# The centring of the first norm of an attention block, moved from ScalarE to GpSimd

## What was changed

For the six batches prepared in the loop, the centring of the first norm leaves ScalarE's units 6 and 7 (two tiles each) and goes to GpSimd's units 6, 8, 10 and 12 (one tile each), as a subtraction and a multiplication in one instruction. The modulation of a tile, on GpSimd in units 9, 11, 13 and 14 before, follows one unit behind the centring: 7, 9, 11 and 13. GpSimd no longer makes the negative mean and its product with the reciprocal deviation for the first norm. The semaphore counts follow.

```diff
+            def centre(b, t):
+                n = 2 * b
+                pool.wait_ge(ln_rs, n + 1)
+                nc.gpsimd.tensor_scalar(Xn[:, t, :], X[:, t, :], mv[:, t, 0:1], rs[:, t:t + 1], ALU.subtract, ALU.mult)\
+                    .then_inc(ln_xhat, 1)
...
             def modulate(b, t):
                 if t == 0:
                     pool.wait_ge(modl_loaded, 16 * (b + 1))
-                    pool.wait_ge(ln_xhat, QT * (b + 1))
+                pool.wait_ge(ln_xhat, QT * (b + 1) if b < 2 else QT * b + t + 1)
...
                 if prep:
                     if u == 5:
-                        rstd(2 * (b + 2), (ln_xn, QT * (b + 2)))
+                        rstd(2 * (b + 2))
+                    if u in (6, 8, 10, 12):
+                        if u == 6:
+                            pool.wait_ge(misc_ready, misc(b, "xT1") + 1)
+                        centre(b + 2, (6, 8, 10, 12).index(u))
...
-                    if u in (9, 11, 13, 14):
-                        modulate(b + 2, (9, 11, 13, 14).index(u))
+                    if u in (7, 9, 11, 13):
+                        modulate(b + 2, (7, 9, 11, 13).index(u))
...
             # ScalarE
-                if prep and u in (6, 7):
-                    if u == 6:
-                        act.wait_ge(misc_ready, misc(b, "xT1") + 1)
-                    centre_in(X, 2 * b, ALL[2 * (u - 6):][:2], ln_xhat)
...
             def aggregate(n):                                    # VectorE
                 wait(dve, ln_rs, n)
+                if n > 4 and n % 2:
+                    dve.wait_ge(ln_xhat, QT * (n // 2 + 1))
```

More of the change, by code:

```diff
@@ L664, in rstd @@
                 if centred:
-                    pool.wait_ge(ln_neg, n - 3)
+                    pool.wait_ge(ln_neg, (n - 3) // 2)
                     pool.wait_ge(ln_rs, n + 1)
                     nc.gpsimd.tensor_tensor(nm[:, :], neg[:, :], rs[:, :], ALU.mult).then_inc(ln_nm, 1)
+            def centre(b, t):
[3 more added lines that the diff above has]
+                    .then_inc(ln_xhat, 1)
             def modulate(b, t):
@@ L1080, in attend @@
                 if u == 2 and 0 < b < B - 1:
-                    centre_in(Xn, 2 * b - 1, ALL[2:4], ln_xn)
+                    centre_in(Xn, b - 1, ALL[2:4], ln_xn)
                 for o in range(2):
@@ L1109, in attend @@
                         evac_v(k, g, idx)
-                if prep and u in (6, 7):
-                    if u == 6:
-                        act.wait_ge(misc_ready, misc(b, "xT1") + 1)
-                    centre_in(X, 2 * b, ALL[2 * (u - 6):][:2], ln_xhat)
                 if prep and u == 17:
-                    centre_in(Xn, 2 * b + 1, ALL[0:2], ln_xn)
+                    centre_in(Xn, b, ALL[0:2], ln_xn)
             ALL = range(QT)
```

## What the kernel has to compute

```
mod = (silu(c) @ wmod).reshape(8, 6, 1, 256); sa, ca, ga, sb, cb, gb = mod[:, 0..5]
h = layernorm(x) * (1 + ca) + sa                 # first norm and modulation
xn = layernorm(h) * gamma + beta                 # second norm, inside attention
k, q, v = split(xn @ w_tok.T); attn = softmax((q k^T + pos_q pos_k^T) / scale + bias)
x = x + ga * (attn @ v)
h = layernorm(x) * (1 + cb) + sb
x = x + gb * fp4_linear(silu(fp4_linear(h, w_gate)) * fp4_linear(h, w_up), w_down)
```

## Where the time went without the edit

| what | before |
|---|---|
| time, median of 3 runs | 917.2 us (915.84 to 917.45) |
| profiled execution: its time, its span | 921.33 us, 919.5 us |
| busy PE / DVE / ACT / POOL, whole span | 814.1 / 819.0 / 643.6 / 642.0 us |
| busy PE / DVE / ACT / POOL from 300 to 400 us (attention) | 93.03 / 92.49 / 90.51 / 84.02 us |
| ScalarE centring of the first norm, L1075 from X | 24 tiles, median 588 ns |
| GpSimd L661 and L667 (negative mean, its product) | 227 and 203 ns each |

### One profiled run, no edit

One profiled execution on the slowest core, in us unless ns is written; L12 is line 12 of the kernel. 1 busy time (PEld: TensorE's weight loads), 2 busy tenths in 40 slices (PEclk: granted clock), 3 DMA queues, 4 the chain that ended last, 5 costly groups with the idle time before them and its releaser, 6 DMA issues.

```text
span 919.5 us, 15522 instructions
## 1 busy us (share of the span) xinstructions
PE 814.1 (89%) x4084; PEld 356.8 (39%) x4084; DVE 819.0 (89%) x2130; ACT 643.6 (70%) x1256; POOL 642.0 (70%) x685
## 2 busy tenths in 40 slices
PE   3644899989989989989989989988889999999997
PEld 1222333333333333323323333322246666666665
DVE  3799899989999999999988979997789999999984
ACT  3342699899899899899898898885644444454442
POOL 2357587987887887888887887673366666666662
PEclk9976899999999999999999999997989999999999
DMA  9887212122232132132132112220021112221301
GB/s 304 276 272 200 65 36 81 59 87 72 60 95 70 44 113 71 36 116 65 46 108 67 53 56 78 58 87 13 7 75 58 60 57 87 63 67 45 93 28 37
DMA packets 58263, 77.33 MB, mean 84 GB/s; under 512 B 8168, under 2 KB 48752, under 8 KB 58176
## 3 DMA queue, kind: packets, MB, share of 16 engines
q1 hardware_dynamic: 52096, 63.61, 22.8%
q10 hardware_dynamic: 6080, 12.73, 4.0%
HBM read 58.08 MB, written 17.97 MB: 83 GB/s over the span
## 4 chain that ended last, share of the span: by engine, by line
PE 57%; ACT 15%; issue 8%; DVE 6%; DMA 1%; POOL 1%; SPq 1%; ACTq 0%; POOLq 0%; DVEq 0%
PE PS L1890 12%; PE PS L1946 10%; PE PS L1758 8%; PE PS L1812 7%; PE PS L1795 7%; ACT PT L1061 4%; PE PS L1794 4%; PE PS L1693 3%; PE PS L1925 3%; DVE PS L1381 2%; ACT Xn L1075 2%; ACT PM L1061 2%; ACT PT L1069 2%; ACT PM L1069 1%; PE PS L1703 1%
## 5 line engine op out<-in xcount | busy, mean ns | idle before, releaser
L1381 DVE CUSTOM_DVE_ANT_0 PS<-PS,arena 128x512 f32<-128x512 f32 x512 | 343.2, 709 | 9.3 <-PE PS L1758 7.9
L1758 PE MATMUL PS<-KS,QS 112*128 112x512 f16 x512 | 198.2, 394 | 32.0 <-DVE mx L1381 17.9
L1061 ACT ACTIVATE PT<-PT 128x512 f32<-128x512 f32 (+1 forms) x256 | 187.7, 735 | 22.2 <-issue 13.1
L1795 PE MATMUL PS<-QS,KS 114*128 114x512 f16 x512 | 165.1, 386 | 21.3 <-ACT PM L1069 11.6
L709 POOL TENSOR_TENSOR PT<-PT,arena 128x512 f32<-128x512 f32 x120 | 151.7, 1273 | 35.5 <-ACT PT L1069 34.9
L709 POOL TENSOR_TENSOR PM<-PM,arena 128x512 f32<-128x512 f32 x120 | 150.2, 1272 | 15.9 <-ACT PM L1069 15.8
L1407 DVE TENSOR_TENSOR PT<-PS,arena 128x512 f32<-128x512 f32 x192 | 131.7, 688 | 32.8 <-PE PS L1795 32.1
L1812 PE MATMUL PS<-PT,Vc 128*32 128x512 f32 x768 | 138.1, 610 | 7.7 <-ACT PT L1061 4.2
L1890 PE MATMUL PS<-WGU,Vn 128*128 128x512 f16 (+1 forms) x576 | 127.8, 368 | 4.7 <-POOL Vn L829 3.0
L1758 PEld LDWEIGHTS PS<-KS,QS 112*128 112x128 f16 x512 | 49.8, 98 | 178.7 <-DVE mx L1381 76.2
L1946 PE MATMUL PS<-WDN,arena 128*128 128x256 f32 (+1 forms) x384 | 100.7, 393 | 0.6 <-ACT arena L1175 0.6
(11 more groups left out here) (182 smaller groups left out, 1369.3 us busy)
## 6 DMA issues: line engine op xcount, KB each, us to landing
qk_d<-QHL SPq DMA_DIRECT2D x32, 256.0 KB, 2.1
QS<-qk_d SPq DMA_DIRECT2D x64, 128.0 KB, 2.9
KS<-qk_d SPq DMA_DIRECT2D x64, 128.0 KB, 2.8
arena<-rows_h ACTq DMA_DIRECT2D x4, 1792.0 KB, 12.3
X<-x SPq DMA_DIRECT2D x8, 512.0 KB, 4.1
MODL<-mod_d SPq DMA_DIRECT2D x16, 256.0 KB, 3.8
wraw<-x SPq DMA_DIRECT2D x8, 512.0 KB, 3.9
x_d<-wraw SPq DMA_DIRECT2D x8, 512.0 KB, 2.9
```

Source lines behind the costliest of these rows:

```text
L1061: nc.scalar.activation(p, p, ACT.Exp).then_inc(done, 1)
L1381: nc.vector.tensor_tensor_reduce(out=score_bank(N_S * g + t), in0=score_bank(N_S * g + t), in1=G[:, HG * g + t // QT, x0:x0 + S][:, ::-1], ...
L1758: nc.tensor.matmul(score_bank(N_S * g + t), QS[0:ROWS_S, h, P * qt:P * (qt + 1)], KS[0:ROWS_S, h, :], start=True, stop=True).then_inc(s_re ...
L1795: nc.tensor.matmul(bank, KS[0:ROWS_ST, h, P * kt:P * (kt + 1)], QS[0:ROWS_ST, h, :], start=not (j in OUTER and bias_on_pe(u, o)), stop=Tru ...
```

## On the chip

The edit hardly moved the run time (-0.42%).

The changed kernel takes 912.63 us (median of 7 runs, 912.37 to 917.25) against 917.2 us for the kernel before (7 runs): a ratio of 0.9958, with a 95% interval of 0.9941 to 0.9974. That is a gain of about 3.9 us (2.4 to 5.4). The ratios of this document are estimated from all runs of both kernels, so they differ a little from the quotient of the two medians; here the medians lie 4.6 us apart.

A forecast was written before the change was run, and what follows sets the result against it. TensorE was taken to bound attention; its waits for ScalarE, 0.55 us per batch, capped the gain at 3.3 us over six, about two thirds of it, 2.2 us, expected: 915.0 us, in 8 of 10 cases 910.0 to 920.5.

The forecast's parts named there:

- TensorE sets the pace: In attention, TensorE was taken as the pacing engine, busy for 93 of 100 us, with VectorE and ScalarE close behind.
- the 13 us taken off ScalarE: Two pairs of centrings leave ScalarE, 2.16 us per batch and 13 us in all: busy time, not time saved.
- the ceiling of 0.55 us per batch: Bound on the gain from TensorE's idle waits for ScalarE, 0.36 us for a copy and 0.19 for an exponential; 3.3 us over six.
- VectorE takes back a part: VectorE, nearly as full, was to take back part of the bounded gain, leaving about two thirds, 2.2 us.
- The forecast's third: The share of the 3.3 us bound lost to VectorE, since about two thirds was expected to remain.
- a centring on GpSimd at 0.73 us: Each centring moved to GpSimd was costed like a two-operand instruction of the same size, 0.73 us.
- the forecast's 2.5 us per batch: GpSimd's added work for four centrings, less small steps that fall away, on an engine busy for 84 of 100 us.
- the end of unit 8's bias adds near 281.9 us: On GpSimd, unit 8's two adds, started at 277.30 us and taking 2.51, move about 2.1 us later.
- hold ScalarE by some 0.9 us: In unit 8 ScalarE's exponential, possible at 281.0 us without both pairs, waits some 0.9 us for GpSimd's bias adds.
- TensorE doesn't see it: GpSimd's hold on ScalarE in unit 8 stays hidden from TensorE, the exponential still coming 1.2 us ahead of before.
- The rival way: GpSimd's centring takes about twice 0.73 us, delaying bias adds of units 7 to 9: 921.4 us; slower by over 0.2%: 0.23.
- Its price of 0.7 us per batch: The rival's cost of bias adds in units 7 to 9 coming after the exponential's old start.

## Review

### Why the prediction was right in direction and too small in size

**The main cause.** Attention runs in units (four heads against one block of 128 keys), 16 to a batch. In each of six batches ScalarE's second pair of centrings, 1.08 us at the end of unit 7, stood ahead of the first exponential and copy of unit 8. In unit 8, which also evacuates the weighed values, the rows of ScalarE print no idle time even without the pair, so TensorE waited behind it. With that pair merely moved to unit 10 of ScalarE, and nothing else taken off any engine, the kernel took 913.61 us against 917.01 (ratio 0.9967, 0.9949 to 0.9985). The stretch from unit 7 to unit 9, taken between the starts of ScalarE's 128x1024 exponential in each, fell from 8.95 to 8.32 us, as with the whole change. Six times 0.63 us is 3.8 us; measured were 3.9 us (2.4 to 5.4).

**Right: TensorE sets the pace, and what counts is its wait, not the 13 us taken off ScalarE.** ScalarE's busy time fell by 10.6 us and the time by 3.9. The Trainium skill (Perfetto Trace Analysis, Optimization Strategies) puts it as keeping the matmul engine from idling on engines that block the critical path. These runs agree: of two equal pairs, moving the one that TensorE waited behind to GpSimd gave a ratio of 0.9955, moving the other 1.0004.

**The step that failed: the ceiling of 0.55 us per batch, taken as the sum of the two idle times printed in TensorE's matmul rows, 0.36 and 0.19 us.** It was under-sized. Printed idle time runs from the modelled end of one matmul to the start of the next. From start to start, against the same matmuls in the changed kernel, TensorE lost 0.53 and 0.26 us at these two places, and 0.22 us at a third. The matmul rows print no idle time there: they show only two matmuls that last 0.81 us where 0.60 is usual. The row of the second one's weight load names the wait, 0.54 us for a copy on ScalarE. Together that is 1.01 us per batch, not 0.55.

**Right in kind: VectorE takes back a part.** It took back 0.37 of 1.01 us, in a new wait of TensorE for a row maximum. The forecast's third had no working behind it, so that the share came out near is luck. Net it was 0.64 us per batch rather than the 0.37 us that the forecast of 2.2 us over six batches came to. So 915.0 us was forecast and 912.63 measured, inside the range of 910.0 to 920.5.

**Mis-sized without consequence: a centring on GpSimd at 0.73 us.** It took 1.22 us, and GpSimd was 25.7 us busier, where the forecast's 2.5 us per batch make 15. The forecast put the end of unit 8's bias adds near 281.9 us of before's timeline; they ended at 280.33 us of after's, in which unit 6's exponential starts 1.96 us sooner, so at about 282.3. The forecast also had GpSimd hold ScalarE by some 0.9 us there; with the centrings shortened to 0.37 us its exponential came only 0.10 us sooner, because ScalarE, rid of unit 6's pair, stood 0.88 us idle for TensorE in unit 7 instead of running ahead. The conclusion that TensorE doesn't see it held: the stretch from unit 7 to 9 took 8.32 us with long and with short centrings.

**The rival way, slower by GpSimd at 921.4 us:** its condition, an instruction of about twice the 0.73 us, nearly came true (1.22 us, 1.7 times), its effect didn't. The bias adds ended at 280.33 us, and the exponential that waits for them began at 280.37, 0.83 us sooner after unit 7's than before (4.24 against 5.07 us). Its price of 0.7 us per batch doesn't follow from the forecast's own sum either: another 0.73 us on 281.9 puts the end of unit 8's adds at 282.6, still ahead of the exponential's old start at 283.16.

### What to carry to other kernels

On an engine that runs its list in order, ask where each piece of side work stands, not how much there is: find the unit in which the pacing engine waits for this one, and move the side work just ahead of it to a unit where the engine itself is waiting. Moving it within the same engine gave here as much, within the intervals, as moving it to another engine (ratios of 0.9967 and 0.9958). To size the gain, set the starts of the same instructions in two like units beside each other (a unit without the side work is a control inside the profile: 8.32 against 8.95 us here); the idle times printed in TensorE's matmul rows, 0.55 us, gave little more than half of the 1.01 us that it lost.

### What the runs showed of the hardware that was not expected

A centring of 128x256 with two values per partition (subtract, multiply) took 1.22 us as one instruction on GpSimd, 0.588 us on ScalarE and 0.40 us on VectorE in this kernel. This operation with one input tensor is thus slower on GpSimd than one with two input tensors of the same size, 0.72 us. The rows of after, by tile (min/median/max in ns):

```profile
L681 POOL TENSOR_TENSOR Xn<-Xn,MODL x30: 712/719/740, 29.3 to 508.5; 128x256 f32<-128x256 f32 x30
...
L673 POOL TENSOR_SCALAR Xn<-X,mv,rs x24: 1208/1224/1234, 132.2 to 504.3; 128x256 f32<-128x256 f32 x24
```

With the centring cut to one column it took 368 ns. Between these two sizes that is (1224 - 368) / 255 = 3.4 ns per column, where the two-input operations of this kernel grow by (1272 - 726) / 256 = 2.1 ns per column between 128x256 and 128x512. The Trainium skill (GPSIMD Engine Reference, Engine selection) has two-input elementwise operations on GpSimd about twice as slow as on VectorE and one-input ones at roughly line rate. For this form with two operations the trace shows the opposite order, and the measurement decides: the centring took 3.1 times VectorE's 0.40 us, the two-input product 1.7 times VectorE's 0.42 us. Why the centring is slow was not tried.

VectorE did not slow down beside the busier GpSimd: its 512 maxima took a mean of 709 ns before and 708 ns after.
